# A recurrent cell with two of its gates in one tanh: i as (1 + tanh(z/2))/2, the cell kept doubled

## The chip, the cores and the metric

The kernel runs on one core of one Trainium2 chip. The metric is the device time of one execution in microseconds (us). The engines that matter are TensorE (PE, matmuls into the accumulation memory PSUM), VectorE (DVE), ScalarE (ACT, activation functions) and GpSimd (POOL). Each has its own instruction stream, works through it in order, and waits for others through semaphores. PSUM is divided into eight banks of 512 float32 per partition; the on-chip working memory is called SBUF.

## The reference

The input x has 32 images of 64 channels and 16 x 16 pixels. Two blocks follow each other, each with a residual. The first normalises x over channels and applies a 3 x 3 convolution (64 to 64 channels, its weights gathered from a shared pool). The second takes each image as 256 tokens of 64 channels, normalises each token, and runs this recurrence over the tokens, one after the other:

```python
def step(carry, xs):
    h, c = carry
    xi_t, xf_t, xg_t, xo_t = xs
    i_t = jax.nn.sigmoid(xi_t + h @ V_i)
    f_t = jax.nn.sigmoid(xf_t + h @ V_f)
    g_t = jnp.tanh(xg_t + h @ V_c)
    o_t = jax.nn.sigmoid(xo_t + h @ V_o)
    c_new = h * c + i_t * g_t
    h_new = o_t * jnp.tanh(c_new)
    return ((h_new, c_new), h_new)
```

The old cell is multiplied with h, not with f, so the f gate is never needed. The 256 steps depend on each other; nothing in them can be done ahead except the projections of the tokens (xi, xg, xo).

## The kernel before

The 32 images are split in two halves of 16. Partitions 0 to 63 hold the 64 channels of one half and partitions 64 to 127 those of the other, so every tile of the recurrence is 128 partitions by 16 images. The program goes over the 16 pixel rows; a row has 16 recurrence steps (w = 0 to 15). Everything else, which is the normalisation and convolution of later rows, the normalisation and projection of the next row's tokens, and the residual and store of finished rows, is written by hand into the gaps of the steps, in a fixed order on each engine (the functions `row_0` and `row` of each engine). PE also gets matmuls on zeros (`fill`) in gaps that would stay empty.

PSUM holds two banks each for i, g and o, one of each pair for even and one for odd rows (`i_ps`, `g_ps`, `o_ps`). Bias and projection of a row's tokens are accumulated there ahead of time. One bank (`cell_ps`) holds the cell and its tanh, one (`conv_ps`) the convolution.

One step goes round the engines like this:

- PE, `step` (line 498): once h of the step before is there (semaphore `h_ready`), it adds h times V to the 16 columns of the step, first for i, then g, then o. Each gate is four small matmuls, and its last one raises `zi_ready`, `zg_ready` or `zo_ready`.
- ACT, `step` (line 748): sigmoid of i into `ih` in SBUF (line 754, waits for `zi_ready`), tanh of g into PSUM beside the cell (line 756, waits for `zg_ready`, raises `ig_ready`), sigmoid of o into `o_sb` (line 758).
- DVE, `new_c` (line 939): one scan instruction forms the new cell. The scan goes along 32 elements, two to an image, as state = factor * state + addend. For an image the factors are 0 and g and the addends i and h*c, so the state is first i and then g*i + h*c.
- ACT, line 762: tanh of the new cell.
- DVE, `new_h`: h = tanh(c) * o (line 948, raises `h_ready`), on which PE goes on, and then h*c for the next step (line 951, raises `hc_ready`).

The factors lie in PSUM (`zero_g`, with g at every second place), the addends in SBUF (`ih`). POOL never touches PSUM: it does the power -1/2 of the normalisations (lines 310 and 316), adds the convolution's bias (line 320) and adds h to the residual for the store (line 329), all from SBUF to SBUF.

At the start, DVE waits for the gates' weights, copies them into a second diagonal block (line 879), and then takes the reciprocals for the first normalisation (line 984).

Of the kernel before, what the change touches and what calls it, by code (L numbers as in the profile page):

```python
# [21 lines left out]
ACT = mybir.ActivationFunctionType  # L22
# [3 lines left out]
B, C, HH, WW = 32, 64, 16, 16  # L26
PIX = HH * WW
HB = B // 2
P = 2 * C
TOK = B * WW  # L30
HTOK = HB * WW
# [10 lines left out]
I, G, O = range(3)  # L42
# [44 lines left out]
def metaformer_block(nc, x, pool, conv_bias, layer_factor, u, v, b, out):  # L87

    ctx = ExitStack()
    with ctx:  # L90

        def sb(name, shape, dt=F32):
            return ctx.enter_context(nc.sbuf_tensor(name, shape, dt))

        def ps(name, shape):
            return ctx.enter_context(nc.psum_tensor(name, shape, F32))

        def sem(name):
            return ctx.enter_context(nc.semaphore(name))
# [15 lines left out]
        u_sb = sb("u_sb", [P, 3, P])  # L115
        v_sb = sb("v_sb", [P, 3, P])
        b_row = sb("b_row", [1, 3, C])
# [21 lines left out]
        tok = sb("tok", [P, 2, WW, HB])  # L139
        tn = sb("tn", [P, HTOK])  # L140
        hist = sb("hist", [P, 2 * WW, HB])
        ih = sb("ih", [P, HB, 2])
        o_sb = sb("o_sb", [P, HB])
        out_sb = sb("out_sb", [P, HB, 2, WW])
        fill_sb = sb("fill_sb", [P, FILL_COLS], BF16)
# [1 line left out]

        i_ps = [ps(f"i_ps_{n}", [P, 2 * HTOK]) for n in range(2)]  # L150
        g_ps = [ps(f"g_ps_{n}", [P, 2 * HTOK]) for n in range(2)]
        o_ps = [ps(f"o_ps_{n}", [P, 2 * HTOK]) for n in range(2)]
        cell_ps = ps("cell_ps", [P, 2 * HTOK])
        conv_bank = ps("conv_ps", [P, 2 * HTOK])
        conv_ps = conv_bank[:, 0:HTOK]
        state = cell_ps[:, 0 : 2 * HB]
        c_now = state.rearrange("p (b e) -> p b e", e=2)[:, :, 1]
        tanh_c = cell_ps[:, 2 * HB : 3 * HB]
        zero_g = cell_ps[:, 4 * HB : 6 * HB]
        zero_g_pairs = zero_g.rearrange("p (b e) -> p b e", e=2)  # L160

        NEAR, FAR = slice(0, HTOK), slice(HTOK, 2 * HTOK)

# [25 lines left out]
        def z_of(gate, parity, cols=slice(0, HTOK)):  # L189
            return {I: i_ps, G: g_ps, O: o_ps}[gate][parity][:, cols]  # L190
# [10 lines left out]
        xb_head_ready, xb_tail_ready = sem("xb_head_ready"), sem("xb_tail_ready")  # L201
        wt_ready, act_taps_ready, dve_taps_ready = sem("wt_ready"), sem("act_taps_ready"), sem("dve_taps_ready")
        b_split, b_mid_ready, bias_ready, last_bias_ready = sem("b_split"), sem("b_mid_ready"), sem("bias_ready"), sem("last_bias_ready")
        std1_ready, inverse1_ready = sem("std1_ready"), sem("inverse1_ready")
        inverse2_ready, std2_ready, eps_set, w_taps_zeroed = sem("inverse2_ready"), sem("std2_ready"), sem("eps_set"), sem("w_taps_zeroed")
        xc_ready, sq1_ready, var1_ready = sem("xc_ready"), sem("sq1_ready"), sem("var1_ready")
# [10 lines left out]
        sum_done, last_summed, out_stored = sem("sum_done"), sem("last_summed"), sem("out_stored")  # L217


        DVE_SETS, X_DMAS, COL_DMAS, GATE_DMAS, BLOCKS = 7, 2, 3, 6, 2  # L220
        OUT_PAIRS = HH // 2 - 1

        block = ctx.enter_context(nc.Block())
# [479 lines left out]
        def _(act):  # L703
# [44 lines left out]
            def step(r, parity, w):  # L748

                n = WW * r + w + 1  # L750
                cols = slice(w * HB, (w + 1) * HB)
                act.wait_ge(zi_ready, n)
                act.wait_ge(hc_ready, n)
                nc.scalar.activation(ih[:, :, 0], z_of(I, parity, cols), ACT.Sigmoid)  # L754
                act.wait_ge(zg_ready, n)
                nc.scalar.activation(zero_g_pairs[:, :, 1], z_of(G, parity, cols), ACT.Tanh).then_inc(ig_ready, 1)  # L756
                act.wait_ge(zo_ready, n)
                nc.scalar.activation(o_sb[:], z_of(O, parity, cols), ACT.Sigmoid).then_inc(o_ready, 1)  # L758
                if n == WW - 2:
                    copy_t(1, 1)  # L760
                act.wait_ge(c_ready, n)
                nc.scalar.activation(tanh_c, c_now, ACT.Tanh).then_inc(th_ready, 1)  # L762

            def row_0():
                for w in range(WW):
# [51 lines left out]
            copy_x(0)  # L817
            std_x(1)
            copy_x(1)
            act.wait_ge(gates_in, 16 * GATE_DMAS)  # L820
            act.wait_ge(dve_set, DVE_SETS)
            nc.scalar.activation(b_pair(0), b_twice(b_row), ACT.Copy).then_inc(bias_ready, 1)
            act.wait_ge(w_taps_zeroed, 1)
# [23 lines left out]
        def _(dve):  # L847
# [22 lines left out]
                nc.vector.memset(xn[:, 1:, :, col], 0.0).then_inc(dve_set, 1)  # L870
            nc.vector.memset(xn[:, HH + 1, :, 1 : 1 + WW], 0.0).then_inc(dve_set, 1)
            nc.vector.memset(w_taps[:], 0.0).then_inc(w_taps_zeroed, 1)
            nc.vector.memset(zero_g, 0.0).then_inc(dve_set, 1)
            nc.vector.memset(ih[:, :, 1], 0.0).then_inc(hc_ready, 1)

            dve.wait_ge(gates_in, 16 * GATE_DMAS)
            dve.wait_ge(v_in, 16 * 3)
            for tile in (u_sb, v_sb):
                nc.vector.tensor_copy(tile[C:P, :, C:P], tile[0:C, :, 0:C]).then_inc(blocks_ready, 1)
            dve.wait_ge(cols_in, 16 * COL_DMAS)  # L880
# [52 lines left out]
            def new_c(r, w):  # L933
                n = WW * r + w + 1

                dve.wait_ge(ig_ready, n)
                dve.wait_ge(hc_ready, n)

                nc.vector.tensor_tensor_scan(  # L939
                    state, zero_g, ih[:].rearrange("p b e -> p (b e)"), 0.0, ALU.mult, ALU.add  # L940
                ).then_inc(c_ready, 1)

            def new_h(r, parity, w):
                n = WW * r + w + 1
                slot = parity * WW + w

                dve.wait_ge(th_ready, n)
                nc.vector.tensor_tensor(hist[:, slot, :], tanh_c, o_sb[:], ALU.mult).then_inc(h_ready, 1)  # L948
                if n < PIX:
                    dve.wait_ge(h_ready, n)  # L950
                    nc.vector.tensor_tensor(ih[:, :, 1], c_now, hist[:, slot, :], ALU.mult).then_inc(hc_ready, 1)  # L951

            def row_0():
                for w in range(WW):
# [85 lines left out]
```

## Time and profile before

| | |
|---|---|
| median of 3 runs | 361.38 us (361.12 to 361.85) |
| the profiled execution | 361.56 us, of which the span of the profile is 359.8 us |
| PE busy | 328.1 us (91%), of which many are the matmuls on zeros |
| DVE busy | 182.5 us (51%) |
| ACT busy | 173.3 us (48%) |
| POOL busy | 63.1 us (18%) |

Busy shares of DVE and ACT near one half, with a chain that visits PE, ACT and DVE in turn, are what a loop looks like in which one engine at a time works and the others wait for it. The chain of waits and the timeline of one step say more than the shares. A start and a duration are given in microseconds there, and a mean duration of one instruction in nanoseconds (ns). Rows of one shape say how a duration grows with the number of elements.

### The profile page before, as it was taken

The page shows a single profiled execution, that of the slowest core. Times are in us where ns is not written, and L with a number is a line of the kernel's source. Part 1 is how long each engine was busy: PE and PEld are TensorE (multiplying, and loading weights), DVE is VectorE, ACT ScalarE, POOL GpSimd, SP SyncE. Part 2 cuts the span into 40 slices and gives each one's busy share as a digit, 9 for nine tenths or more (in the row PEclk, how much of TensorE's full clock was granted, in tenths as well). Part 3 has the DMA queues.
Part 4 walks back from the last instruction along what each step waited for, and adds up shares of the span by engine and source line. Part 5 has one row for each costly group of instructions (what it writes and reads, how often), then busy time and mean ns, then how long its engine had stood idle before and what let it go on. Part 6 is the DMA issues. An engine that isn't in the chain of part 4 may idle for free.

```text
span 359.8 us, 18676 instructions
## 1 busy us (share of the span) xinstructions
PE 328.1 (91%) x7879; PEld 252.9 (70%) x7879; DVE 182.5 (51%) x898; ACT 173.3 (48%) x1177; POOL 63.1 (18%) x86
## 2 busy tenths in 40 slices
PE   8999999999999999999999999999999999999883
PEld 6877777676777767677776767777676777766652
DVE  4555554454555445454544545454454545545442
ACT  1464544455544445554444555444454554445342
POOL 4010212212012221201222120122212012201000
PEclk9999999999999999999999999999999999999997
DMA  8720000100010000100001000100001000010101
GB/s 162 136 47 5 2 4 5 31 4 5 3 31 4 5 5 2 34 2 5 5 2 33 5 3 4 31 5 4 2 5 34 2 4 5 3 33 5 16 5 16
DMA packets 25994, 6.36 MB, mean 18 GB/s; under 512 B 23638, under 2 KB 25734, under 8 KB 25910
## 3 DMA queue, kind: packets, MB, share of 16 engines
q1 hardware_dynamic: 21398, 4.45, 6.8%
q10 hardware_dynamic: 4320, 0.66, 1.3%
q8 instruction: 62, 1.02, 1.2%
q14 instruction: 22, 0.18, 0.2%
q0 software_dynamic: 192, 0.05, 0.1%
HBM read 3.07 MB, written 2.82 MB: 16 GB/s over the span
## 4 chain that ended last, share of the span: by engine, by line
PE 38%; ACT 26%; DVE 25%; issue 8%; DMA 2%; POOL 0%
PE i_ps L506 19%; DVE cell_ps L939 14%; DVE hist L948 11%; ACT ih L754 11%; ACT cell_ps L762 10%; PE conv_ps L446 5%; ACT cell_ps L756 5%; PE o_ps L388 2%; DMA x_sb<-in_x 2%; PE g_ps L489 2%; PE i_ps L388 2%; PE o_ps L468 1%; PE g_ps L506 1%; PE o_ps L506 1%; PE conv_ps L515 1%
## 5 line engine op out<-in xcount | busy, mean ns | idle before, releaser
L939 DVE TENSOR_TENSOR_SCAN cell_ps<-cell_ps,ih 128x32 f32<-128x32 f32 x256 | 59.3, 232 | 93.7 <-ACT cell_ps L756 90.7
L754 ACT ACTIVATE ih<-i_ps 128x16 f32<-128x16 f32 x256 | 47.5, 185 | 116.3 <-PE i_ps L506 116.0
L506 PEld LDWEIGHTS i_ps<-hist,v_sb 64*32 64x32 f32 x2040 | 39.4, 104 | 76.0 <-DVE hist L948 72.1
L446 PE MATMUL conv_ps<-xn,w_taps 128*128 128x128 f32 x540 | 90.6, 293 | 0.4
L506 PE MATMUL i_ps<-hist,v_sb 64*32 64x16 f32 x2040 | 64.1, 190 | 24.4 <-DVE hist L948 16.7
L948 DVE TENSOR_TENSOR hist<-cell_ps,o_sb 128x16 f32<-128x16 f32 x256 | 44.7, 175 | 60.1 <-ACT cell_ps L762 60.1
L446 PEld LDWEIGHTS conv_ps<-xn,w_taps 128*128 128x128 f32 x540 | 69.7, 191 | 3.8 <-issue 0.2
L762 ACT ACTIVATE cell_ps<-cell_ps 128x16 f32<-128x16 f32 x256 | 43.0, 168 | 48.5 <-DVE cell_ps L939 48.0
L506 PE MATMUL g_ps<-hist,v_sb 64*32 64x16 f32 x2040 | 58.8, 179 | 0.0
L506 PE MATMUL o_ps<-hist,v_sb 64*32 64x16 f32 x2040 | 58.8, 179 | 0.0
L316 POOL TENSOR_TENSOR rstd<-var,mhalf 128x2 f32<-128x2 f32 x31 | 22.0, 708 | 165.2 <-ACT var L744 165.2
L951 DVE TENSOR_TENSOR ih<-cell_ps,hist 128x16 f32<-128x16 f32 x255 | 44.6, 175 | 8.8
L758 ACT ACTIVATE o_sb<-o_ps 128x16 f32<-128x16 f32 x256 | 46.9, 183 | 0.1
L756 ACT ACTIVATE cell_ps<-g_ps 128x16 f32<-128x16 f32 x256 | 43.1, 168 | 0.1
L506 PEld LDWEIGHTS o_ps<-hist,v_sb 64*32 64x32 f32 x2040 | 41.2, 110 | 0.0
L506 PEld LDWEIGHTS g_ps<-hist,v_sb 64*32 64x32 f32 x2040 | 41.0, 110 | 0.0
L515 PE MATMUL g_ps<-fill_sb 128*128 128x256 bf16 x217 | 38.5, 275 | 0.0
L515 PE MATMUL conv_ps<-fill_sb 128*128 128x256 bf16 x214 | 35.0, 286 | 1.1 <-DVE fill_sb L849 1.1
L329 POOL TENSOR_TENSOR out_sb<-tok,hist 128x256 f32<-128x256 f32 (+1 forms) x16 | 11.7, 731 | 83.0 <-DVE hist L948 83.0
L515 PEld LDWEIGHTS conv_ps<-fill_sb 128*128 128x128 bf16 x214 | 19.3, 102 | 6.5 <-issue 2.4
L310 POOL TENSOR_TENSOR rstd<-var,mhalf 128x4 f32<-128x4 f32 x14 | 14.2, 1017 | 41.6 <-ACT var L721 41.6
L515 PEld LDWEIGHTS g_ps<-fill_sb 128*128 128x128 bf16 x217 | 16.3, 98 | 4.1
(122 smaller groups left out, 316.4 us busy)
## 6 DMA issues: line engine op xcount, KB each, us to landing
out<-out_sb SPq DMA_DIRECT2D x14, 128.0 KB, 2.8
x_sb<-in_x SPq DMA_DIRECT2D x2, 768.0 KB, 8.6
pool_rows<-in_L_conv_shared_weight SPq DMA_DIRECT2D x1, 704.0 KB, 4.7
x_sb<-in_x ACTq DMA_DIRECT2D x2, 256.0 KB, 6.5
out<-out_sb SPq DMA_DIRECT2D x3, 64.0 KB, 2.7
w_rows<-pool_rows SPq DMA_DIRECT2D x3, 24.0 KB, 4.5
w_rows<-pool_rows ACTq DMA_DIRECT2D x3, 24.0 KB, 4.8
out<-out_sb ACTq DMA_DIRECT2D x1, 64.0 KB, 3.4
```

The source lines that it names most:

```text
L316: nc.gpsimd.tensor_tensor(rstd2[:, cols], var2[:, cols], mhalf[:, cols], ALU.pow).then_inc(rstd2_ready, 1)
L388: last = nc.tensor.matmul(bank[s * C : (s + 1) * C, HTOK + n * P : HTOK + (n + 1) * P], rstd[:, 2 * n + s : 2 * n + s + 1].broadcast_to([P ...
L446: last = nc.tensor.matmul(conv_ps.rearrange("p (b w) -> p b w", w=WW)[:, images], w_taps[:, tap, :], xn[:, k + dy, images, dx : dx + WW], ...
L506: last = nc.tensor.matmul(z[q : q + COL_TILE], v_sb[rows, gate, q : q + COL_TILE], hist[rows, slot, :], start=False, stop=True, skip_group ...
L515: nc.tensor.matmul(bank[:, FAR], fill_sb[:, 0:P], fill_sb[:], start=start, stop=True, skip_group_check=True)
L754: nc.scalar.activation(ih[:, :, 0], z_of(I, parity, cols), ACT.Sigmoid)
L756: nc.scalar.activation(zero_g_pairs[:, :, 1], z_of(G, parity, cols), ACT.Tanh).then_inc(ig_ready, 1)
L758: nc.scalar.activation(o_sb[:], z_of(O, parity, cols), ACT.Sigmoid).then_inc(o_ready, 1)
L762: nc.scalar.activation(tanh_c, c_now, ACT.Tanh).then_inc(th_ready, 1)
L939: nc.vector.tensor_tensor_scan(state, zero_g, ih[:].rearrange("p b e -> p (b e)"), 0.0, ALU.mult, ALU.add).then_inc(c_ready, 1)
L948: nc.vector.tensor_tensor(hist[:, slot, :], tanh_c, o_sb[:], ALU.mult).then_inc(h_ready, 1)
L951: nc.vector.tensor_tensor(ih[:, :, 1], c_now, hist[:, slot, :], ALU.mult).then_inc(hc_ready, 1)
```

## The change

The sigmoid of i is written as (1 + tanh(z/2))/2. The half in z/2 goes into the weights: i's bias, U and V are multiplied by 0.5 once, at the start, on DVE. Then i and g need the same function, and one ACT instruction computes both, from the two banks of the row's parity, which now lie next to each other in one PSUM tensor (`ig_ps`). The outer half is not computed at all: the kernel keeps twice the cell. The scan takes three elements of an image: with factors 0, 1, g and addends t, 1, 2hc (t is tanh(z/2)) the state is t, then 1 + t, then g * (1 + t) + 2hc, which is twice the new cell. The tanh of the cell scales its input by 0.5. Factors and addends lie in one SBUF tile (`terms`), because one instruction writes t into the addends and g into the factors. The scan's factors are no longer in PSUM.

```diff
-        ih = sb("ih", [P, HB, 2])
+        terms = sb("terms", [P, 6 * HB + 4])
...
-        i_ps = [ps(f"i_ps_{n}", [P, 2 * HTOK]) for n in range(2)]
-        g_ps = [ps(f"g_ps_{n}", [P, 2 * HTOK]) for n in range(2)]
+        ig_ps = ps("ig_ps", [P, 4 * 2 * HTOK])
+        banks = ig_ps[:].rearrange("p (q g n) -> p q g n", q=2, g=2)
+        i_ps = [banks[:, n, 0] for n in range(2)]
+        g_ps = [banks[:, n, 1] for n in range(2)]
...
-        state = cell_ps[:, 0 : 2 * HB]
-        c_now = state.rearrange("p (b e) -> p b e", e=2)[:, :, 1]
-        tanh_c = cell_ps[:, 2 * HB : 3 * HB]
-        zero_g = cell_ps[:, 4 * HB : 6 * HB]
-        zero_g_pairs = zero_g.rearrange("p (b e) -> p b e", e=2)
+        state = cell_ps[:, 0 : 3 * HB]
+        c_now = state.rearrange("p (b e) -> p b e", e=3)[:, :, 2]
+        tanh_c = cell_ps[:, 3 * HB : 4 * HB]
+        addends, factors = terms[:, 0 : 3 * HB], terms[:, 3 * HB : 6 * HB]
+        addend = addends.rearrange("p (b e) -> p e b", e=3)
+        factor = factors.rearrange("p (b e) -> p e b", e=3)
+        i_and_g = terms[:, 0 : 6 * HB + 4].rearrange("p (g m) -> p g m", g=2)[:, :, 0 : 3 * HB : 3]
...
-                act.wait_ge(zi_ready, n)
+                act.wait_ge(zg_ready, n)
                 act.wait_ge(hc_ready, n)
-                nc.scalar.activation(ih[:, :, 0], z_of(I, parity, cols), ACT.Sigmoid)
-                act.wait_ge(zg_ready, n)
-                nc.scalar.activation(zero_g_pairs[:, :, 1], z_of(G, parity, cols), ACT.Tanh).then_inc(ig_ready, 1)
+                nc.scalar.activation(
+                    i_and_g,
+                    banks[:, parity, :, cols], ACT.Tanh,
+                ).then_inc(ig_ready, 1)
...
-                nc.scalar.activation(tanh_c, c_now, ACT.Tanh).then_inc(th_ready, 1)
+                nc.scalar.activation(tanh_c, c_now, ACT.Tanh, scale=0.5).then_inc(th_ready, 1)
...
-            act.wait_ge(gates_in, 16 * GATE_DMAS)
+            act.wait_ge(i_halved, 1)
...
-            nc.vector.memset(zero_g, 0.0).then_inc(dve_set, 1)
-            nc.vector.memset(ih[:, :, 1], 0.0).then_inc(hc_ready, 1)
+            nc.vector.memset(factor[:, 0], 0.0).then_inc(dve_set, 1)
+            nc.vector.memset(factor[:, 1], 1.0).then_inc(dve_set, 1)
+            nc.vector.memset(addend[:, 1], 1.0).then_inc(dve_set, 1)
+            nc.vector.memset(addend[:, 2], 0.0).then_inc(hc_ready, 1)
 
             dve.wait_ge(gates_in, 16 * GATE_DMAS)
             dve.wait_ge(v_in, 16 * 3)
+            for at in (b_row[:, I], u_sb[0:C, I, 0:C], v_sb[0:C, I, 0:C]):
+                nc.vector.tensor_scalar(at, at, 0.5, None, ALU.mult).then_inc(i_halved, 1)
+            dve.wait_ge(i_halved, 3)
...
                 nc.vector.tensor_tensor_scan(
-                    state, zero_g, ih[:].rearrange("p b e -> p (b e)"), 0.0, ALU.mult, ALU.add
+                    state, factors, addends, 0.0, ALU.mult, ALU.add
                 ).then_inc(c_ready, 1)
...
-                    nc.vector.tensor_tensor(ih[:, :, 1], c_now, hist[:, slot, :], ALU.mult).then_inc(hc_ready, 1)
+                    nc.vector.tensor_tensor(addend[:, 2], c_now, hist[:, slot, :], ALU.mult).then_inc(hc_ready, 1)
```

The order of ACT's instructions, from the first step of the program to the start of the second, before the change:

```order
L754 ACTIVATE ih<-i_ps 128x16 [waits hc_ready,zi_ready]
L756 ACTIVATE cell_ps<-g_ps 128x16 [waits zg_ready]
L758 ACTIVATE o_sb<-o_ps 128x16 [waits zo_ready]
L762 ACTIVATE cell_ps<-cell_ps 128x16 [waits c_ready]
L736 ACTIVATE sq<-g_ps 128x128 [waits tc_ready]
L740 ACTIVATE tc_sb<-g_ps 128x128
```

And the same place with the change (`sq` and `tc_sb` belong to the token normalisation):

```order
L759 ACTIVATE terms<-ig_ps 128x2x16 [waits hc_ready,zg_ready]
L764 ACTIVATE o_sb<-o_ps 128x16 [waits zo_ready]
L768 ACTIVATE cell_ps<-cell_ps 128x16 [waits c_ready]
L741 ACTIVATE sq<-ig_ps 128x128 [waits tc_ready]
L745 ACTIVATE tc_sb<-ig_ps 128x128
```

A step has three ACT instructions where it had four. The first of them waits for z of g, where it waited for z of i; what follows stands in the same order.

The order of DVE's instructions around the first step, before the change (the scan is printed as SCALAR_TENSOR_TENSOR; its shape is that of what it writes):

```order
L917 SCALAR_TENSOR_TENSOR tok<-g_ps,lf_col,xb_sb 128x16x8 [waits conv_ready]
L939 SCALAR_TENSOR_TENSOR cell_ps<-cell_ps,ih 128x32 [waits hc_ready,ig_ready,xb_head_ready]
L948 TENSOR_TENSOR hist<-cell_ps,o_sb 128x16 [waits th_ready]
L951 TENSOR_TENSOR ih<-cell_ps,hist 128x16 [waits h_ready]
L939 SCALAR_TENSOR_TENSOR cell_ps<-cell_ps,ih 128x32 [waits hc_ready,ig_ready]
```

And with the change:

```order
L928 SCALAR_TENSOR_TENSOR tok<-ig_ps,lf_col,xb_sb 128x16x8 [waits conv_ready]
L950 SCALAR_TENSOR_TENSOR cell_ps<-terms 128x48 [waits hc_ready,ig_ready,xb_head_ready]
L959 TENSOR_TENSOR hist<-cell_ps,o_sb 128x16 [waits th_ready]
L962 TENSOR_TENSOR terms<-cell_ps,hist 128x16 [waits h_ready]
L950 SCALAR_TENSOR_TENSOR cell_ps<-terms 128x48 [waits hc_ready,ig_ready]
```

Nothing moved; the scan writes 48 elements instead of 32, and reads only `terms`, which lies in SBUF, where it read `cell_ps` (PSUM) and `ih` (SBUF).

The order of DVE's instructions at the start of the program, with the change (before it, the rows of lines 887 were not there, and the copies waited for `v_in` and `gates_in` themselves):

```order
L887 TENSOR_SCALAR b_row<-b_row 1x64 [waits v_in,gates_in]
L887 TENSOR_SCALAR u_sb<-u_sb 64x64
L887 TENSOR_SCALAR v_sb<-v_sb 64x64
L890 COPY u_sb<-u_sb 64x3x64 [waits i_halved]
L890 COPY v_sb<-v_sb 64x3x64
L892 TENSOR_TENSOR bias_lf<-bias_col,lf_col 128x1 [waits cols_in]
L995 RECIPROCAL rstd<-std 128x4 [waits std1_ready,x_head_in,bias_lf_ready]
```

Three multiplications by 0.5 stand between the arrival of the weights and the copies, and with them ahead of the first reciprocal.

## Rows read from the trace of the kernel before

**Rows 1.** The page's chain that ended last: shares of the span by engine.
```profile
PE 38%; ACT 26%; DVE 25%; issue 8%; DMA 2%; POOL 0%
```

**Rows 2.** The same chain in order of time, one step (start us, us, what).
```profile
187.28 0.18 ACT ih L754
187.46 0.09 ACT cell_ps L756
...
187.57 0.24 DVE cell_ps L939
...
187.84 0.18 ACT cell_ps L762
...
188.03 0.19 DVE hist L948
...
188.27 0.29 PE i_ps L506 x8
```

**Rows 3.** The scan, line 939: count, durations min/median/max in ns, first and last start.
```profile
L939 DVE TENSOR_TENSOR_SCAN cell_ps<-cell_ps,ih x256: 231/232/244, 20.7 to 355.1; 128x32 f32<-128x32 f32 x128
```

**Rows 4.** Timeline of one step: start, duration, engine, line, what [idle before].
```profile
180.40 0.25 PE L506 MATMUL i_ps<-hist,v_sb 64*32 64x16 f32 x8 [0.16 <-DVE hist L948]
...
180.49 0.23 PE L506 MATMUL g_ps<-hist,v_sb 64*32 64x16 f32 x8
...
180.72 0.19 ACT L754 ACTIVATE ih<-i_ps 128x16 f32<-128x16 f32 x1 [0.16 <-PE i_ps L506]
180.81 0.17 ACT L756 ACTIVATE cell_ps<-g_ps 128x16 f32<-128x16 f32 x1
```

**Rows 5.** ACT's groups by line and shape: count | busy us, mean ns | idle before.
```profile
L758 ACT ACTIVATE o_sb<-o_ps 128x16 f32<-128x16 f32 x256 | 46.9, 183 | 0.1
...
L717 ACT ACTIVATE xc_sb<-o_ps 128x256 f32<-128x256 f32 x16 | 6.1, 380 | 0.0
...
L740 ACT ACTIVATE tc_sb<-i_ps 128x128 f32<-128x128 f32 x16 | 4.4, 272 | 0.0
```

**Rows 6.** DVE's groups by line.
```profile
L948 DVE TENSOR_TENSOR hist<-cell_ps,o_sb 128x16 f32<-128x16 f32 x256 | 44.7, 175 | 60.1 <-ACT cell_ps L762 60.1
...
L929 DVE TENSOR_TENSOR tn<-i_ps,tc_sb 128x128 f32<-128x128 f32 x16 | 4.7, 292 | 0.6 <-PE i_ps L388 0.6
...
L881 DVE TENSOR_TENSOR bias_lf<-bias_col,lf_col 128x1 f32<-128x1 f32 x1 | 0.2, 159 | 0.0
```

**Rows 7.** Timeline of DVE at the start of the program.
```profile
10.29 0.28 DVE L879 COPY u_sb<-u_sb 64x192 f32<-64x192 f32 x1 [4.40 <-DMA v_sb<-in_L_ffn_V_o]
10.50 0.27 DVE L879 COPY v_sb<-v_sb 64x192 f32<-64x192 f32 x1
...
11.35 0.18 DVE L984 RECIPROCAL rstd<-std 128x4 f32<-128x4 f32 x1 [0.39 <-ACT std L809]
```

**Rows 8.** Timeline of POOL, from 200 to 222 us, one pixel row.
```profile
201.25 0.72 POOL L316 TENSOR_TENSOR rstd<-var,mhalf 128x2 f32<-128x2 f32 x1 [7.22 <-ACT var L744]
204.00 0.69 POOL L316 TENSOR_TENSOR rstd<-var,mhalf 128x2 f32<-128x2 f32 x1 [2.03 <-ACT var L744]
209.23 0.73 POOL L329 TENSOR_TENSOR out_sb<-tok,hist 128x256 f32<-128x256 f32 x1 [4.53 <-DVE hist L948]
213.03 1.02 POOL L310 TENSOR_TENSOR rstd<-var,mhalf 128x4 f32<-128x4 f32 x1 [3.06 <-ACT var L721]
214.04 0.93 POOL L320 TENSOR_SCALAR xb_sb<-x_sb,bias_lf 128x256 f32<-128x256 f32 x1
```

**Rows 9.** Timeline of DVE: the scans that start while POOL works.
```profile
201.96 0.23 DVE L939 TENSOR_TENSOR_SCAN cell_ps<-cell_ps,ih 128x32 f32<-128x32 f32 x1 [0.46 <-ACT cell_ps L756]
...
204.59 0.23 DVE L939 TENSOR_TENSOR_SCAN cell_ps<-cell_ps,ih 128x32 f32<-128x32 f32 x1 [0.24 <-ACT cell_ps L756]
...
209.82 0.23 DVE L939 TENSOR_TENSOR_SCAN cell_ps<-cell_ps,ih 128x32 f32<-128x32 f32 x1 [0.46 <-ACT cell_ps L756]
...
213.74 0.23 DVE L939 TENSOR_TENSOR_SCAN cell_ps<-cell_ps,ih 128x32 f32<-128x32 f32 x1 [0.46 <-ACT cell_ps L756]
```

More of the change, by code:

```diff
@@ L203, in metaformer_block @@
         b_split, b_mid_ready, bias_ready, last_bias_ready = sem("b_split"), sem("b_mid_ready"), sem("bias_ready"), sem("last_bias_ready")
+        i_halved = sem("i_halved")
         std1_ready, inverse1_ready = sem("std1_ready"), sem("inverse1_ready")
@@ L217, in metaformer_block @@
         sum_done, last_summed, out_stored = sem("sum_done"), sem("last_summed"), sem("out_stored")
-        DVE_SETS, X_DMAS, COL_DMAS, GATE_DMAS, BLOCKS = 7, 2, 3, 6, 2
+        DVE_SETS, X_DMAS, COL_DMAS, GATE_DMAS, BLOCKS = 9, 2, 3, 6, 2
         OUT_PAIRS = HH // 2 - 1
```

## The prediction, made before the changed kernel was run

> **What bounds the kernel now.** Begin with the chain that ended last, by engine: PE 38%, ACT 26% and DVE 25% share it, and no engine owns it [rows 1]. So the busy shares decide nothing; it is a loop over three engines. The chain in order of time shows the loop: ACT's sigmoid of i (start 187.28), its tanh of g, DVE's scan (187.57), ACT's tanh of the cell (187.84), DVE's h (188.03), PE's matmuls (188.27) [rows 2]. POOL and the DMAs are not in it. The scan's row gives the pitch: 256 scans from 20.7 to 355.1 us are 255 steps of 334.4/255 = 1.311 us [rows 3]. The loop is thus 93% of the span, and 0.01 us on its path is worth 256 x 0.01 = 2.6 us. The timeline of one step then shows which instruction waits for which: ACT's sigmoid of i was idle for 0.16 us and started when PE's i was done, and tanh of g started 0.09 us behind it [rows 4]. Sigmoid of o, the h*c of line 951 and the work for later rows lie beside the path.
>
> **Part 1: from PE's matmuls to the end of ACT's tanh.** Before, ACT starts on i at 180.72 and its tanh of g ends at 180.81 + 0.17 = 180.98, so this part of the path takes 0.26 us [rows 4]. Now ACT cannot start before z of g is there. PE's i ends at 180.40 + 0.25 = 180.65 and its g at 180.49 + 0.23 = 180.72 [rows 4]; between these rounded ends and the trace's resolution I take 0.065 us as the later start. What is the one instruction worth? No row has an activation of 32 elements. The 128- and the 256-element copy into SBUF take 272 and 380 ns, so an element costs 108/128 = 0.84 ns, and the 16-element sigmoid into SBUF takes 183 ns [rows 5]; 16 elements more make 183 + 13 = 196, and as the sigmoid into `ih`, written with gaps, shows 0.19 us in the timeline [rows 4], I take 198 ns. Sum: 0.065 + 0.198 = 0.263 against 0.26. The instruction that was saved was already mostly covered, since ACT starts the second one 0.09 us behind the first; the start that comes later eats what is left. I take 0.00. The far ends: 0.065 + 0.17 - 0.26 = -0.03 us (as if 32 elements cost no more than the 16 of the tanh in rows 4), and, if crossing from one bank to the other cost as much as a second instruction, 0.065 + 0.09 + 0.19 - 0.26 = +0.08. The slope row is by far the nearest; it leaves perhaps 0.01 to either side.
>
> **Part 2: the scan.** It goes from 32 to 48 elements, and stands whole on the path. Its 32 elements take 232 ns [rows 3]. A tensor_tensor of one element takes 159 ns, of 16 elements 175 and of 128 elements 292 [rows 6], so (292 - 175)/112 = 1.04 ns an element on the same fixed part. If the scan has that fixed part too, its element costs (232 - 159)/32 = 2.28 ns, and 16 more cost 36 ns. The ends: 17 ns, if it has the slope of the tensor_tensor and a larger fixed part; 116 ns, if it has no fixed part at all (232/2). I take 36, as the fixed part of a short DVE instruction is what the rows show best. What was hidden about the scan is nothing: DVE is idle before it (0.46 us in rows 9) and ACT waits for it. Over 256 steps: 256 x 0.036 = +9.2 us.
>
> The Trainium skill (DVE: opcode table, instruction layouts, handler registers and perf-mode slots, section Datapath and trigger behaviour) says that the scan feeds its result back to an earlier stage and runs at half throughput. Taking twice the 1.04 ns of the rows, 16 elements are 33 ns, and the sum below would be 0.7 us less.
>
> **Part 3: what comes behind.** Tanh of the cell keeps its 16 elements, with a step of three instead of two and a scale; h and h*c keep their shapes. I count these at nothing. The sigmoid of o waits for z of o and stands one instruction earlier; it has the scan and the tanh of the cell to finish in (187.57 to 188.03, 0.46 us [rows 2]), so neither gain nor loss. h*c now goes into `terms`; before most scans DVE is idle for 0.46 us behind it [rows 9], as room for work of other rows, and that stays.
>
> **Part 4: what gets absorbed.** In a few steps PE is still at its in-order work for other rows when h comes, and there a longer loop costs less. From the scan of 204.59 to that of 209.82 four steps take 5.23 us, 1.308 each [rows 9]; the mean pitch of 1.311 is 0.003 above it, so at most 255 x 0.003 = 0.8 us can be absorbed; I take -0.3. The gaps of PE become 0.036 us longer on 1.31; the fills stay.
>
> **Part 5: the start.** Two more memsets end well before DVE's wait for the weights, which is 4.40 us long [rows 7]. The three multiplications stand behind that wait. Copies follow each other at 10.50 - 10.29 = 0.21 us, and between the last of this group and the reciprocal at 11.35 DVE is idle for 0.39 us [rows 7]. Three times 0.16 to 0.21 us less 0.39 is 0.1 to 0.25, and PE's first spread of the normalisation waits for that reciprocal. I take +0.2; the ends are 0 (fills cover it) and 0.6 (no cover at all). What is queued behind it on DVE is the normalisation of rows 0 and 1, all of it before the first step.
>
> **Sum.** 361.56 (the profiled execution) + 0.0 + 9.2 - 0.3 + 0.2 = 370.7; the median of the runs shown is 0.2 below that execution, so 370.5 us.
>
> **Rivals.**
>
> *The scan is held up by POOL.* Before, every DVE instruction of the loop has an input in PSUM; the scan took its factors from `cell_ps`. Now both its inputs are in SBUF, and POOL reads SBUF too. If the two can't read at once and DVE must wait until POOL's instruction ends, the price can be read off: in one pixel row the second L316 ends at 204.69 and a scan starts at 204.59 (0.10 us), L329 ends at 209.96 against 209.82 (0.14), L310 at 214.05 against 213.74 (0.31), and the first L316 ends at 201.97 just behind the scan of 201.96 (0.01) [rows 8, 9]. That is 0.56 us in a row, and over some 15 rows 8.4 us: 370.5 + 8.4 = 378.9 us. If L320, which follows L310 at once, also went ahead of the scan, 12 rows x 0.93 = 11 us would come on top, 390. Because POOL's work is started by ACT and by h, it keeps its place relative to the scan when the loop gets longer. Against it: L310 and L316 read two or four elements and take 0.7 to 1.0 us, so they need hardly any of that time for reading, and only L329, with 256 elements, is likely to read for long; if L329 alone held the scan, it would be 15 x 0.14 = 2.1, so 372.6, which I count to the forecast. No row of before has a DVE instruction with two SBUF inputs while POOL works, so the profile does not decide it.
>
> The Trainium skill (SBUF — State Buffer, section Who interferes with whom) states that a DVE instruction with two SBUF inputs contends with a GpSimd instruction that reads SBUF, and that whoever is first keeps the shared ports for the whole instruction while the other blocks. By that rule the time is the 378.9 of this rival.
>
> *The activation over two banks costs like two.* Then part 1 is +0.08 us, 256 x 0.08 = 20, and the time 391. For it speaks only that no row has one; the three-dimensional copies elsewhere run on one bank.
>
> *Faster.* The activation of 32 elements takes as long as one of 16, since a fixed cost dominates it (0.17 of 0.17 us), and the scan's slope is that of the tensor_tensor. Then a step changes by -0.03 + 0.017 = -0.013 us, and the kernel takes 361.4 - 3.3 - 0.1 = 358 us. It turns there when activation and scan together take under 0.43 us (0.26 - 0.065 + 0.232). Even with 185 ns for the activation the scan's 16 elements would have to cost under 13 ns. The slope rows speak against it.
>
> **How the numbers follow.** Forecast, with its shades up to L329 alone: 0.60, its own range 367.5 to 373.5 (0.01 us either way in part 1 is 2.6 us, the scan's slope at 1.04 instead of 2.28 ns would be -4.9). Held up by POOL: 0.23, 376 to 382, and 0.03 for the 390 of it. Two banks: 0.04. Faster, or eaten up to the point where it is no change: 0.10 in all. 0.2% (0.7 us) is about what a measurement of this kernel can tell from no change. Faster 0.06, same 0.04, slower 0.90. The range 365.5 to 381 leaves out some 0.1 at the low side and 0.1 at the high side.
>
> **What would show it.** In the profile after, the scan's group should have a mean near 268 ns (33 to 36 more), the activation that writes `terms` one near 198, and the chain should show ACT's start 0.065 us later behind PE's first matmul. A pitch of 1.345 us (first to last scan over 255) confirms the sum. Scans that start late or last long exactly where POOL works would show the first rival: a maximum of the scan's durations, or of the idle time before it, far above the median. A duration near 280 ns on `terms` would show the second. The forecast is wrong if the scan's duration grows by less than 20 or more than 50 ns, or if ACT starts on `terms` at another distance than the 0.065.

## The result, and the profile after

The changed kernel takes 382.22 us (median) against 361.75 for the kernel before in the same runs: 1.058 times as long, 95% interval 1.055 to 1.061. The forecast of 370.5 us had the sign of the change and one of its causes, the longer scan, but less than half of its size; 382.2 also lies above its range of 365.5 to 381.

In some executions the granted clock of TensorE fell from 2.4 to 1.2 GHz for a stretch, so steps are compared below in stretches of the traces at 2.4 GHz, and two medians with much time at 1.2 GHz (408.9 and 400.9 us) are not compared. The profiled execution of the changed kernel (385.61 us) holds one stretch at 1.2:

```profile
10.10:24.40 14.30, 13.85 (x193) 11.56 (x192) 8.09 (x31) 7.87 (x29) 0.30 (x1) 1.00 0.53 113
24.60:38.10 13.50, 13.50 (x214) 11.48 (x214) 5.27 (x25) 3.35 (x22) 1.23 (x2) 0.50 0.01 2
38.20:379.00 340.80, 299.19 (x7417) 227.22 (x7413) 174.78 (x822) 134.59 (x866) 57.24 (x71) 1.00 0.05 9
```

These are three windows of the changed kernel: from:to and length in us, then busy time (and instructions) of PE, weight loads, DVE, ACT and POOL, then the granted clock (0.50 is 1.2 GHz). The loop from 38.2 us on ran at full clock, so its steps can be compared with those of before. The scans give the pitch in such a stretch, first for the kernel before, then for the changed one (count, durations min/median/max in ns, first and last start):

```profile
L939 DVE TENSOR_TENSOR_SCAN cell_ps<-cell_ps,ih x236: 231/232/244, 42.0 to 349.9; 128x32 f32<-128x32 f32 x118
```

```profile
L950 DVE TENSOR_TENSOR_SCAN cell_ps<-terms x230: 266/267/268, 51.1 to 369.0; 128x48 f32<-128x48 f32 x115
```

That is (349.9 - 42.0)/235 = 1.310 us a step before and (369.0 - 51.1)/229 = 1.388 after: 0.078 us more, and 255 x 0.078 = 19.9 of the 20.5 us. So nearly all of the loss lies in the loop. The page's chain and its two largest groups of interest, after:

```profile
PE 40%; DVE 26%; ACT 23%; issue 8%; DMA 2%; POOL 0%; DVEq 0%
...
L950 DVE TENSOR_TENSOR_SCAN cell_ps<-terms 128x48 f32<-128x48 f32 x256 | 68.3, 267 | 107.4 <-ACT terms L759 104.0
...
L759 ACT ACTIVATE terms<-ig_ps 128x32 f32<-128x32 f32 x256 | 54.8, 214 | 148.1 <-PE ig_ps L511 147.4
```

ACT's share of the chain fell from 26 to 23% [rows 1], although the loop got longer: an instruction was saved, and its time came back as waiting for PE. ACT now idles 147.4 us for PE in front of this group; before, it was 116.0 us in front of the sigmoid of i. The timeline of one step shows where:

```profile
200.73 0.21 ACT L759 ACTIVATE terms<-ig_ps 128x32 f32<-128x32 f32 x1 [0.67 <-PE ig_ps L511]
...
200.98 0.27 DVE L950 TENSOR_TENSOR_SCAN cell_ps<-terms 128x48 f32<-128x48 f32 x1 [0.50 <-ACT terms L759]
...
201.28 0.17 ACT L768 ACTIVATE cell_ps<-cell_ps 128x16 f32<-128x16 f32 x1 [0.27 <-DVE cell_ps L950]
201.48 0.17 DVE L959 TENSOR_TENSOR hist<-cell_ps,o_sb 128x16 f32<-128x16 f32 x1 [0.23 <-ACT cell_ps L768]
...
201.71 0.32 PE L511 MATMUL ig_ps<-hist,v_sb 64*32 64x16 f32 x16
...
202.12 0.21 ACT L759 ACTIVATE terms<-ig_ps 128x32 f32<-128x32 f32 x1 [0.67 <-PE ig_ps L511]
```

From the start of h (201.48) to ACT's first instruction (202.12) it is 0.64 us. Before, h started at 188.03 [rows 2] and the sigmoid of i that followed at 188.58, 0.55 us later:

```profile
188.58 0.19 ACT L754 ACTIVATE ih<-i_ps 128x16 f32<-128x16 f32 x1 [0.58 <-PE i_ps L506]
```

The rest of the chain (scan end to tanh, tanh to h, h to PE) kept its times.

The start of the program costs nothing that shows:

```profile
10.18 0.18 DVE L887 TENSOR_SCALAR b_row<-b_row 1x64 f32<-1x64 f32 x1 [4.35 <-DMA v_sb<-in_L_ffn_V_o]
...
10.60 0.29 DVE L890 COPY u_sb<-u_sb 64x192 f32<-64x192 f32 x1
...
11.30 0.47 DVE L995 RECIPROCAL rstd<-std 128x4 f32<-128x4 f32 x2
```

The three multiplications take 0.42 us in front of the copies, which is what DVE had been idle ahead of the reciprocals [rows 7]; the first scan starts at 20.7 us in both kernels [rows 3]. The weights landed 0.11 us earlier in this execution (10.18 against 10.29), so about 0.1 us may be hidden there.

### The profile page after: what moved, and what is told of

Its sections match the earlier page's. It is cut to its first block, busy times and chain, and to the rows that moved or that the text cites. A ratio compares the mean times of both kernels' runs of the same rounds, so it can differ in the third digit from the quotient of the medians.

```text
span 383.8 us, 18425 instructions
## 1 busy us (share of the span) xinstructions
PE 335.5 (87%) x7879; PEld 257.4 (67%) x7879; DVE 192.8 (50%) x903; ACT 147.9 (39%) x921; POOL 63.1 (16%) x86
## 3 DMA queue, kind: packets, MB, share of 16 engines
q8 instruction: 62, 1.02, 1.1%
## 4 chain that ended last, share of the span: by engine, by line
PE 40%; DVE 26%; ACT 23%; issue 8%; DMA 2%; POOL 0%; DVEq 0%
PE ig_ps L511 25%; DVE cell_ps L950 16%; ACT terms L759 13%; DVE hist L959 10%; ACT cell_ps L768 10%; PE conv_ps L451 3%; PE o_ps L393 2%; PE ig_ps L494 2%; DMA x_sb<-in_x 2%; PE ig_ps L393 2%; PE o_ps L473 1%; PE conv_ps L520 1%; PE o_ps L511 1%; PE ig_ps L414 0%; PE conv_ps L429 0%
## 5 line engine op out<-in xcount | busy, mean ns | idle before, releaser
L950 DVE TENSOR_TENSOR_SCAN cell_ps<-terms 128x48 f32<-128x48 f32 x256 | 68.3, 267 | 107.4 <-ACT terms L759 104.0
L511 PEld LDWEIGHTS ig_ps<-hist,v_sb 64*32 64x32 f32 x4080 | 56.1, 108 | 95.3 <-DVE hist L959 93.8
L511 PE MATMUL ig_ps<-hist,v_sb 64*32 64x16 f32 x4080 | 81.0, 185 | 40.8 <-DVE hist L959 26.0
L759 ACT ACTIVATE terms<-ig_ps 128x32 f32<-128x32 f32 x256 | 54.8, 214 | 148.1 <-PE ig_ps L511 147.4
L962 DVE TENSOR_TENSOR terms<-cell_ps,hist 128x16 f32<-128x16 f32 x255 | 45.8, 179 | 8.8
L520 PE MATMUL ig_ps<-fill_sb 128*128 128x256 bf16 x225 | 39.9, 275 | 0.0
L494 PE MATMUL ig_ps<-tn,u_sb 128*128 128x128 f32 x128 | 28.0, 304 | 0.1
L494 PEld LDWEIGHTS ig_ps<-tn,u_sb 128*128 128x128 f32 x128 | 19.6, 194 | 1.4 <-issue 0.3
L520 PEld LDWEIGHTS ig_ps<-fill_sb 128*128 128x128 bf16 x225 | 17.1, 98 | 4.2
L393 PE MATMUL o_ps<-ident,rstd 128*64 128x128 f32 x188 | 17.6, 295 | 0.2 <-POOL rstd L321 0.2
```

The lines of the kernel that those rows point to most:

```text
L393: last = nc.tensor.matmul(bank[s * C : (s + 1) * C, HTOK + n * P : HTOK + (n + 1) * P], rstd[:, 2 * n + s : 2 * n + s + 1].broadcast_to([P ...
L494: last = nc.tensor.matmul(z_of(gate, k % 2, cols), u_sb[:, gate, :], tn[:, cols], start=False, stop=True, skip_group_check=True,)
L511: last = nc.tensor.matmul(z[q : q + COL_TILE], v_sb[rows, gate, q : q + COL_TILE], hist[rows, slot, :], start=False, stop=True, skip_group ...
L520: nc.tensor.matmul(bank[:, FAR], fill_sb[:, 0:P], fill_sb[:], start=start, stop=True, skip_group_check=True)
L759: nc.scalar.activation(i_and_g, banks[:, parity, :, cols], ACT.Tanh,).then_inc(ig_ready, 1)
L950: nc.vector.tensor_tensor_scan(state, factors, addends, 0.0, ALU.mult, ALU.add).then_inc(c_ready, 1)
```

## The experiments

**Theories.** A: g comes late. ACT sees z of g about 0.09 us after z of i; the spacing of ACT's two activations before was PE's spacing and not ACT's own. B: g is seen 0.065 us after i, as the matmul records say, and what is missing is a cost of the new instruction or of the new layout.

### One wait alone

The kernel before, with this edit:

```diff
-                act.wait_ge(zi_ready, n)
+                act.wait_ge(zg_ready, n)
                 act.wait_ge(hc_ready, n)
                 nc.scalar.activation(ih[:, :, 0], z_of(I, parity, cols), ACT.Sigmoid)
```

> The kernel before, with one wait changed: the sigmoid of i waits for z of g instead of z of i. Theory A (g comes late): z of g is seen by ACT 0.092 us after z of i, although the matmul records stand 0.063 us apart, and two short activations can start about 0.08 us apart. Then a step becomes 0.092 + 0.08 - 0.092 = 0.080 us longer, 255 x 0.080 = 20.4, and the time is 381.8 us. Theory B (z of g is seen 0.063 us after z of i, and the 0.092 us between the two activations before was ACT's own spacing): the step becomes 0.063 us longer, and the time is 377.5 us.

Measured: 408.9 us (median), a time that is not compared. In a stretch at 2.4 GHz the scans, and ACT's timeline in it, with DVE's h of the first step:

```profile
L939 DVE TENSOR_TENSOR_SCAN cell_ps<-cell_ps,ih x71: 231/231/232, 111.0 to 209.1; 128x32 f32<-128x32 f32 x71
```

```profile
150.72 0.17 DVE L948 TENSOR_TENSOR hist<-cell_ps,o_sb 128x16 f32<-128x16 f32 x1 [0.23 <-ACT cell_ps L762]
```

```profile
151.36 0.18 ACT L754 ACTIVATE ih<-i_ps 128x16 f32<-128x16 f32 x1 [0.67 <-PE g_ps L506]
151.44 0.18 ACT L756 ACTIVATE cell_ps<-g_ps 128x16 f32<-128x16 f32 x1
```

The step is (209.1 - 111.0)/70 = 1.401 us. From h to ACT's start it is 151.36 - 150.72 = 0.64, the same as in the changed kernel, with the sigmoid of 16 elements behind the wait. So the new instruction and the new layout have no part in the late start: z of g is seen 0.09 us after z of i. And the tanh of g now starts 0.08 us behind the sigmoid, closer than the 0.09 of before, where it must therefore have waited for PE. Theory A holds on both points. Its 1.390 was 0.01 too low: the sigmoid takes 185 ns as before, but the tanh that starts closer behind it takes 181 ns instead of 168. Its end stays 0.26 us behind the sigmoid's start (151.62 - 151.36 here, 180.98 - 180.72 before [rows 4]). So the two activations need 0.26 us even when both inputs are there, and the tanh's earlier start gains nothing.

### The longer scan alone

The kernel before with a scan over three elements, two activations and the factors in PSUM:

```diff
-        ih = sb("ih", [P, HB, 2])
+        ih = sb("ih", [P, HB, 3])
...
-        state = cell_ps[:, 0 : 2 * HB]
-        c_now = state.rearrange("p (b e) -> p b e", e=2)[:, :, 1]
+        state = cell_ps[:, 0 : 3 * HB]
+        c_now = state.rearrange("p (b e) -> p b e", e=3)[:, :, 2]
...
-        zero_g = cell_ps[:, 4 * HB : 6 * HB]
+        zero_g = cell_ps[:, 4 * HB : 7 * HB]
...
```

> The kernel before, with the scan over three elements of an image (factors 0, 1, g and addends i, 0, hc) and everything else kept: sigmoid and tanh as two activations, factors in PSUM. It isolates the longer scan. Both theories: the scan takes 267 ns instead of 232, a step is 0.035 us longer, the time 361.4 + 8.9 = 370.3 us. If the scan of the changed kernel is as long as it is because both inputs are in SBUF, it is shorter than 267 here.

Measured: 372.27 us (median), 1.032 times before (1.025 to 1.039). Its groups, and its scans in a long stretch:

```profile
L941 DVE TENSOR_TENSOR_SCAN cell_ps<-cell_ps,ih 128x48 f32<-128x48 f32 x256 | 68.0, 266 | 94.4 <-ACT cell_ps L756 91.3
...
L754 ACT ACTIVATE ih<-i_ps 128x16 f32<-128x16 f32 x256 | 49.5, 193 | 118.3 <-PE i_ps L506 117.4 <-PE i_ps L489 0.2
...
L756 ACT ACTIVATE cell_ps<-g_ps 128x16 f32<-128x16 f32 x256 | 45.1, 176 | 0.1
```

```profile
L941 DVE TENSOR_TENSOR_SCAN cell_ps<-cell_ps,ih x236: 265/266/266, 42.9 to 359.9; 128x48 f32<-128x48 f32 x118
```

The scan takes 266 ns with its factors in PSUM and 267 with both inputs in SBUF, so the place of the inputs does not matter to a scan that nothing holds up, and the length costs 34 ns. The step is (359.9 - 42.9)/235 = 1.349 us, 0.039 more than before, not 0.034. The tanh of g makes the rest: it takes 176 ns where it took 168 (0.17 us in [rows 4]). It now writes every third place instead of every second, but that is not what it pays for, as one of the two steps shows in which it starts well behind the sigmoid:

```profile
58.81 0.19 ACT L754 ACTIVATE ih<-i_ps 128x16 f32<-128x16 f32 x1 [0.40 <-PE i_ps L506]
59.06 0.17 ACT L756 ACTIVATE cell_ps<-g_ps 128x16 f32<-128x16 f32 x1
```

There it takes 168 ns, with the same gaps, into PSUM. In the other steps it starts 0.093 us behind the sigmoid and ends 76 ns after the sigmoid's end, as it did before. The sigmoid, which writes every third place in SBUF, has grown from 185 to 193 ns. So the 8 ns are most likely the sigmoid's, passed on to the tanh behind it; no run changes the two apart.

### The merged instruction split again

The changed kernel with two tanhs:

```diff
-                act.wait_ge(zg_ready, n)
+                act.wait_ge(zi_ready, n)
                 act.wait_ge(hc_ready, n)
-                nc.scalar.activation(
-                    i_and_g,
-                    banks[:, parity, :, cols], ACT.Tanh,
-                ).then_inc(ig_ready, 1)
+                nc.scalar.activation(addend[:, 0], z_of(I, parity, cols), ACT.Tanh)
+                act.wait_ge(zg_ready, n)
+                nc.scalar.activation(factor[:, 2], z_of(G, parity, cols), ACT.Tanh).then_inc(ig_ready, 1)
```

> The changed kernel, with the one activation split again into tanh of i (waits for z of i) and tanh of g (waits for z of g), both into SBUF. The scan stays at 48 elements with both inputs in SBUF. Theory A: the start is that of before, the tanh of g takes 185 ns into SBUF instead of 168 into PSUM; a step is 0.035 + 0.017 = 0.052 us longer than before, the time 361.4 + 13.3 = 374.7 us, 7.5 below the changed kernel. A rival, that the later times come from the new layout (banks side by side, both inputs of the scan in SBUF) and not from the merged instruction: the time stays near 382.

Measured: 376.64 us (median), 1.042 times before (1.039 to 1.045).

```profile
L761 ACT ACTIVATE terms<-ig_ps 128x16 f32<-128x16 f32 x256 | 49.2, 192 | 0.1
```

```profile
L949 DVE TENSOR_TENSOR_SCAN cell_ps<-terms x154: 265/267/269, 149.9 to 358.9; 128x48 f32<-128x48 f32 x154
```

The step is (358.9 - 149.9)/153 = 1.366 us, 0.022 shorter than with the merged instruction: merging is a loss in itself. The rival (the layout) falls. It is 2 us above the expected 374.7, since the tanh of g, with a step of three into SBUF, takes 192 ns and not 185.

### Durations by themselves

A tail behind the last step of the changed kernel, on engines that have nothing else to do. On ACT, as pairs of output and input (`two` reads both banks and `same` one; `gaps` writes every third place of a tile and `pair` side by side):

```diff
...
+            forms = [
+                (a_out[:, 0, 0:HB], i_ps[0][:, 0:HB]),
+                (a_out[:, 1, 0 : 2 * HB], i_ps[0][:, 0 : 2 * HB]),
+                (pair(2), same(0)),
+                (pair(3), two(0)),
+                (gaps(4), two(0)),
+                (gaps(5), same(0)),
+                (a_out[:, 6, 0 : 3 * HB], i_ps[0][:, 0 : 3 * HB]),
+                (cell_ps[:, 4 * HB : 6 * HB], i_ps[0][:, 0 : 2 * HB]),
+                (cell_ps[:, 6 * HB : 8 * HB].rearrange("p (g m) -> p g m", g=2), two(0)),
+            ]
...
```

> The changed kernel with a tail behind the last step, for durations only (its time is longer by the tail). On ACT alone, one after the other, tanh of: 16 elements; 32 of one bank; 2 x 16 of one bank; 2 x 16 of two banks; 2 x 16 of two banks with gaps of three in the output; the same from one bank; 48 of one bank; 32 into PSUM; 2 x 16 of two banks into PSUM; then four of 16 with no wait between. Slope theory: 183, 196, 196, and 214 wherever the two banks are read. Shape theory: 214 wherever there are 2 x 16. Gap theory: 214 only with gaps. The four without a wait start 0.08 us apart by theory A, 0.092 by theory B. On DVE: scans of 16, 32, 48, 96 elements with both inputs in SBUF (half rate: about 2.1 ns an element, so 198, 232, 265, 365), then 32 and 48 with the factors in PSUM (the same if the place of the inputs does not matter). Then three additions of 256 elements alone, and eight scans of 48 and three additions while POOL adds 256 elements four times. Lock theory: scans that start while POOL works wait for its end, up to 0.7 us. If only POOL's reading counts: some scans are 0.05 to 0.3 us longer, the others not. No contention: 267 throughout.

The timeline of ACT: 16 elements; 32 of one bank; 2 x 16 of two banks; 2 x 16 of two banks with gaps of three; the same of one bank; 2 x 16 of two banks into PSUM. Behind it, the line's own durations (min/median/max of the seven into SBUF):

```profile
381.43 0.18 ACT L894 ACTIVATE a_out<-ig_ps 128x16 f32<-128x16 f32 x1 [1.21 <-DVE s_in L1081]
...
381.64 0.20 ACT L894 ACTIVATE a_out<-ig_ps 128x32 f32<-128x32 f32 x1
...
382.10 0.20 ACT L894 ACTIVATE a_out<-ig_ps 128x32 f32<-128x32 f32 x1
...
382.33 0.21 ACT L894 ACTIVATE a_out<-ig_ps 128x32 f32<-128x32 f32 x1
...
382.57 0.21 ACT L894 ACTIVATE a_out<-ig_ps 128x32 f32<-128x32 f32 x1
...
383.27 0.18 ACT L894 ACTIVATE cell_ps<-ig_ps 128x32 f32<-128x32 f32 x1
```

```profile
L894 ACT ACTIVATE a_out<-ig_ps x7: 183/197/213, 381.4 to 382.8; 128x32 f32<-128x32 f32 x5, 128x16 f32<-128x16 f32 x1, 128x48 f32<-128x48 f32 x1
```

The gap theory holds. 32 elements take 197 ns (0.20) from one bank or two, flat or as 2 x 16; they take 213 (0.21) as soon as the output goes to every third place in SBUF, from two banks or one. So the 196 of the slope was good for an output without gaps, and the 2 ns that were added for gaps should have been 16. Into PSUM without gaps it is 182.

The four tanhs of 16 elements that wait for nothing, the first alone and then all four:

```profile
383.48 0.18 ACT L898 ACTIVATE a_out<-ig_ps 128x16 f32<-128x16 f32 x1
...
383.48 0.41 ACT L898 ACTIVATE a_out<-ig_ps 128x16 f32<-128x16 f32 x4
```

They end (0.41 - 0.18)/3 = 0.077 us apart. The second starts 0.080 us behind the first, which is theory A's value, the later ones 0.064 and 0.063 behind the one before, and the last takes 205 ns where the first takes 184.

On DVE and POOL (scans with both inputs in SBUF, with the factors in PSUM, then the second of eight while POOL adds 256 elements, and a scan after that, alone again):

```profile
384.50 0.27 DVE L1089 TENSOR_TENSOR_SCAN cell_ps<-s_in 128x48 f32<-128x48 f32 x1
...
385.46 0.27 DVE L1089 TENSOR_TENSOR_SCAN cell_ps<-o_ps,s_in 128x48 f32<-128x48 f32 x1
...
387.48 0.77 DVE L1089 TENSOR_TENSOR_SCAN cell_ps<-s_in 128x48 f32<-128x48 f32 x1
...
390.69 0.27 DVE L1089 TENSOR_TENSOR_SCAN cell_ps<-s_in 128x48 f32<-128x48 f32 x1
```

```profile
387.41 0.72 POOL L375 TENSOR_TENSOR p_out<-tok,hist 128x256 f32<-128x256 f32 x1 [9.01 <-DVE s_out L1112]
```

The first rival of the prediction exists. A scan that starts 0.07 us into POOL's addition takes 0.77 us instead of 0.27. It ends at 388.25, so it was released about 0.27 before that, at 387.98: 0.57 us after the addition's start and 0.15 us before its end at 388.13. The three scans that follow meet an addition each in the same way and take 0.77 us too. So what holds a scan seems to be some part of the addition and not the whole of it, but the profile's page calls spans on POOL rough, and the 0.15 us hang on POOL's recorded end. The 0.50 us is more than the 0.05 to 0.3 expected from reading alone and less than the whole addition. The three DVE additions that were to meet POOL came after it was done and show nothing.

The Trainium skill (SBUF — State Buffer, section Who interferes with whom) has the ports held for the whole instruction; the trace agrees that the two contend (0.77 us instead of 0.27), and differs on how long (0.57 of the recorded 0.72 us).

### The gaps, on the path

The changed kernel with the activation writing 32 elements side by side into a tile of its own. The scan then reads constants for t and g, so this kernel leaves the coupling of the gates to the cell out.

```diff
+        dense = sb("dense", [P, 2, HB])
...
                 nc.scalar.activation(
-                    i_and_g,
+                    dense[:],
                     banks[:, parity, :, cols], ACT.Tanh,
...
+            nc.vector.memset(factor[:, 2], 0.5).then_inc(dve_set, 1)
+            nc.vector.memset(addend[:, 0], 0.5).then_inc(dve_set, 1)
...
```

> The changed kernel, with the one activation writing its 32 elements side by side into a tile of its own instead of at every third place of the scan's inputs; the scan reads constants for t and g, so the cell isn't the reference's, and only the times count. If the gaps of three cost 16 ns on the path, as the probe shows in isolation, the activation takes 197 ns instead of 214, a step is 0.016 to 0.017 us shorter, and the time is 382.2 - 4.2 = 378.0 us. If the 214 come from the two banks or from the place of the z in PSUM, the time stays at 382.

Measured: 380.36 us (median), 1.050 times before (1.047 to 1.053). The median lies 2.4 us above the expected 378.0, and the shortest execution, 377.9 us, meets it; the step decides. The activation's group, and the scans in a stretch at full clock:

```profile
L760 ACT ACTIVATE dense<-ig_ps 128x32 f32<-128x32 f32 x256 | 50.6, 198 | 147.5 <-PE ig_ps L512 146.8
```

```profile
L953 DVE TENSOR_TENSOR_SCAN cell_ps<-terms x62: 255/267/268, 136.1 to 219.8; 128x48 f32<-128x48 f32 x62
```

198 instead of 214 ns, and a step of (219.8 - 136.1)/61 = 1.372 us, 0.016 shorter. The gaps cost on the path what they cost alone.

### POOL's addition, later

The changed kernel, with POOL's addition of line 334 set off by h*c instead of h:

```diff
-                gp.wait_ge(h_ready, WW * r + steps)
+                gp.wait_ge(hc_ready, min(WW * r + steps + 1, PIX))
```

> The changed kernel, with POOL's addition of h (line 334) waiting for h*c instead of h, so that it starts about 0.21 us later against the loop. The probe shows that a scan with both inputs in SBUF that starts during this addition goes on only from about 0.58 us after the addition's start. Theory of the reading part: the scan that started 0.634 us behind the addition now starts 0.425 us behind it and takes about 0.42 us instead of 0.267 in these 16 steps; 16 x 0.15 = 2.4, and the time is 384.6 us. If POOL's whole instruction (0.735 us) held the scan, scans would already have been held by 0.1 us in the changed kernel, and would be by 0.31 now: 387. If POOL does not matter in the loop: 382.2.

Measured: 400.9 us (median), a time that is not compared. Even the shortest execution, 385.9 us, lies between the 384.6 and the 387 of two of the theories, so the trace decides. One addition and the scan in it, in this kernel:

```profile
160.95 0.74 POOL L334 TENSOR_TENSOR out_sb<-tok,hist 128x256 f32<-128x256 f32 x1 [5.13 <-DVE terms L962]
```

```profile
161.37 0.43 DVE L950 TENSOR_TENSOR_SCAN cell_ps<-terms 128x48 f32<-128x48 f32 x1 [0.50 <-ACT terms L759]
```

And in the changed kernel itself, an ordinary row and the one exception:

```profile
157.33 0.73 POOL L334 TENSOR_TENSOR out_sb<-tok,hist 128x256 f32<-128x256 f32 x1 [4.92 <-DVE hist L959]
...
46.33 0.73 POOL L334 TENSOR_TENSOR out_sb<-tok,hist 128x256 f32<-128x256 f32 x1 [1.93 <-DVE hist L959]
```

```profile
157.96 0.27 DVE L950 TENSOR_TENSOR_SCAN cell_ps<-terms 128x48 f32<-128x48 f32 x1 [0.50 <-ACT terms L759]
...
46.87 0.32 DVE L950 TENSOR_TENSOR_SCAN cell_ps<-terms 128x48 f32<-128x48 f32 x1 [0.50 <-ACT terms L759]
```

A scan 0.42 us behind the addition's start takes 0.43 us; one 0.63 us behind takes 0.27; the single one at 0.54 us took 0.32. The two that are held end 0.85 to 0.86 us after the addition's start, where a scan would end that was released about 0.58 us after it; the third starts later than that and is free. So the hold acts in the loop as in the tail, and the changed kernel is free of it in 15 of its 16 additions because its scans come 0.05 us after the release. That is luck of the order of events, not a property of the change. What the held scans add to a whole run stays an estimate: 16 of about 0.16 us (0.43 - 0.27) each, 2.6 us.

Two more readings narrow the condition. In the run with the longer scan alone, whose factors are in PSUM, one scan of 48 elements starts 0.49 us behind the same addition, earlier than the exception's 0.54. It takes 0.27 us, where a hold to 0.58 would have made it some 0.35:

```profile
42.45 0.74 POOL L329 TENSOR_TENSOR out_sb<-tok,hist 128x256 f32<-128x256 f32 x1 [1.89 <-DVE hist L950]
```

```profile
42.94 0.27 DVE L941 TENSOR_TENSOR_SCAN cell_ps<-cell_ps,ih 128x48 f32<-128x48 f32 x1 [0.46 <-ACT cell_ps L756]
```

In the changed kernel POOL's powers, of two elements and of four, hold no scan, 0.30 and 0.76 us behind their start:

```profile
43.71 0.69 POOL L321 TENSOR_TENSOR rstd<-var,mhalf 128x2 f32<-128x2 f32 x1 [1.17 <-ACT var L749]
...
205.77 1.02 POOL L315 TENSOR_TENSOR rstd<-var,mhalf 128x4 f32<-128x4 f32 x1 [3.30 <-ACT var L726]
```

```profile
44.01 0.27 DVE L950 TENSOR_TENSOR_SCAN cell_ps<-terms 128x48 f32<-128x48 f32 x1 [0.30 <-ACT terms L759]
...
206.53 0.27 DVE L950 TENSOR_TENSOR_SCAN cell_ps<-terms 128x48 f32<-128x48 f32 x1 [0.50 <-ACT terms L759]
```

## Why the prediction was wrong

**What bounds the kernel.** Right: the loop over PE, ACT and DVE, with the pitch as the measure. 97% of the loss is pitch.

**Part 1 is the step that failed**, with both of its terms too small. I had it at 0.00; it is +0.045 us, or 11.5 us over 255 steps.

- The start: I took 0.065 us, the distance of the matmul records, and the trace has 0.092. The records of PE's matmuls carry modelled ends, as the profile's page says; what counts is when the waiting engine starts. That number was in the rows: ACT's tanh of g started 0.09 us after the sigmoid of i [rows 4]. I read these 0.09 as ACT's own spacing ("already mostly covered, since ACT starts the second one 0.09 us behind the first"). The first experiment shows that ACT can start the second after 0.08, so the tanh of g had been waiting for PE, and any instruction that waits for both pays the full 0.092. The prediction named this as a sign of being wrong: a start on `terms` at another distance than 0.065.
- The activation: I took 198 ns from the slope, and it takes 214. The slope was right (197 in the tail, 198 with side-by-side output in the loop); the gaps of three in the SBUF output cost 16 ns for 32 elements. I did see that `ih`, with gaps of two, was 2 ns over `o_sb`, and carried just those 2 ns over.
- The ends that I wrote down, -0.03 and +0.08, held the 0.045, but I gave the middle only 0.01 to either side. With the ends 0.11 us apart and 2.6 us at stake for every 0.01, the range of the forecast was too narrow where it mattered.

**Part 2, the scan.** Right: 267 ns, 35 more against 36. The tail has 199, 232, 266 and 366 ns for 16, 32, 48 and 96 elements, 2.1 ns each. By the half throughput that the Trainium skill gives (DVE: opcode table, instruction layouts, handler registers and perf-mode slots, section Datapath and trigger behaviour) the estimate was 33, and the trace agrees (34 to 35).

**Part 3.** Right: tanh of the cell 168 ns and h 174 to 175, as before. **Part 4.** At most some tenths of a microsecond, as expected; runs do not resolve it. **Part 5.** 0.1 to 0.2 too high: the idle 0.39 us covered the three multiplications, which overlap more than I allowed (0.42 us for all three with the wait behind them).

**The rivals.** The scan held up by POOL: the mechanism is real, the price in this kernel is 0.05 us in one step. My argument against it (only the 256-element addition reads for long) was half of the answer; the other half is that a scan goes on about 0.58 us into it. The powers, 0.42 of the 0.56 us a row in this rival's price, hold nothing. That the measured 382.2 lies near this rival's 378.9 is a coincidence: the scans' durations rule it out. The activation over two banks: no cost at all, 197 ns from one or two. Faster: no.

The terms as measured, per step: start +0.092, activation 214 instead of the 261 (0.093 + 0.168) from the sigmoid's start to the end of the tanh, scan +0.035; 0.092 + 0.214 - 0.261 + 0.035 = 0.080 against the 0.078 of the pitch.

## What to carry to other kernels

Two instructions on one engine whose inputs arrive one after the other are a pipeline; merging them saves the engine's time but makes the first wait for the second's input. On a latency chain it pays only if it shortens the time from the first start to the last end by more than the gap between the inputs. Here it shortened that time by 0.047 us (from 261 to 214 ns) and waited 0.092; that the tanh saved takes 168 ns by itself says nothing, as most of it was overlapped. Read that gap from the start of the instruction that waits, not from the producer's records, and ask of each spacing which of two engines sets it. And where a tile moves from PSUM to SBUF, so that a DVE instruction gets two SBUF inputs, check where POOL's work on SBUF falls against it.

## What the runs showed of the hardware

- ACT's output at every third place of an SBUF tile costs about 0.5 ns an element: 213 instead of 197 ns for 32 elements, and for 16 elements 192 to 193 against 185 at every second place and 183 without gaps. Into PSUM no such cost shows: 168 ns with gaps of two, and with gaps of three in the two steps where no activation starts just ahead. Reading two PSUM banks in one instruction cost nothing (197 ns).
- Activations that follow each other closely end about 0.077 us apart, and one that starts sooner behind another takes longer instead (181 instead of 168 ns in the first experiment, up to 205 instead of 184 in the tail).
- DVE's scan with two SBUF inputs is held by POOL's addition of 256 elements until about 0.58 us after the addition's recorded start, although the record lasts 0.72 to 0.74. With its factors in PSUM one scan that started 0.49 us in was not held. POOL's powers of two elements (0.69 us) and of four (1.02 us) held no scan that started 0.30 and 0.76 us in.
- TensorE's granted clock fell to 1.2 GHz at about 24.5 us in the changed kernel's profile, after PE had been busy for 13.85 of 14.30 us, and stayed there for 13.5 us, in which PE was busy throughout (the windows above). What set it off was not tested. The whole execution took 3.4 us more than the median.
